# Attention and mixture of experts: TensorE's jobs of a batch in a written order

**Trace summary.** One profiled execution on the slowest core, in us unless ns is written; L12 is line 12 of the kernel. 1 busy time (PEld: TensorE's weight loads), 2 busy tenths in 40 slices (PEclk: granted clock), 3 DMA queues, 4 the chain that ended last, 5 costly groups with the idle time before them and its releaser, 6 DMA issues. The chain is left out here.

```text
span 1198.0 us, 19274 instructions
## 1 busy us (share of the span) xinstructions
PE 1084.6 (91%) x6000; PEld 436.5 (36%) x6000; DVE 912.8 (76%) x1439; ACT 754.5 (63%) x1408; POOL 408.7 (34%) x473
## 2 busy tenths in 40 slices
PE   2699999999999999999999999983999999999998
PEld 1122222222222222222222222222666566566665
DVE  3988888888888888888888888913776776766762
ACT  1178878878787878887878788881434334334332
POOL 4223224332232232332323221001454554555554
PEclk7599999999999999999999999996999999999999
DMA  5254253252451542424415324001223123223231
GB/s 126 68 99 94 73 112 91 62 100 55 99 98 30 104 88 60 100 56 97 100 38 105 85 45 91 11 2 45 98 89 150 79 89 149 79 89 149 80 116 62
DMA packets 69891, 100.67 MB, mean 84 GB/s; under 512 B 9520, under 2 KB 61488, under 8 KB 67760
## 3 DMA queue, kind: packets, MB, share of 16 engines
q1 hardware_dynamic: 68944, 98.86, 32.3%
q10 hardware_dynamic: 864, 0.79, 0.2%
HBM read 69.47 MB, written 30.15 MB: 83 GB/s over the span
## 5 line engine op out<-in xcount | busy, mean ns | idle before, releaser
L498 DVE TENSOR_REDUCE neg_max<-pair_ps 128x2 f32<-128x1024 f32 x512 | 610.0, 1221 | 95.6 <-PE pair_ps L657 93.0
L596 ACT ACTIVATE probs<-ring_ps 128x512 f32<-128x512 f32 x1024 | 545.6, 603 | 121.6 <-PE ring_ps L670 121.6
L670 PE MATMUL ring_ps<-q_rows,k_rows 50*128 50x512 bf16 x1024 | 314.9, 385 | 21.6 <-ACT probs L596 12.3
L657 PE MATMUL pair_ps<-k_rows,q_rows 48*128 48x512 bf16 x1024 | 260.3, 394 | 29.1 <-DVE neg_max L498 25.8
L682 PE MATMUL pv_ps<-probs,v_ext 128*32 128x512 f32 x2048 | 273.6, 606 | 0.7 <-ACT probs L596 0.7
L670 PEld LDWEIGHTS ring_ps<-q_rows,k_rows 50*128 50x128 bf16 x1024 | 78.3, 94 | 374.7 <-ACT probs L596 307.1
L833 POOL TENSOR_TENSOR gate_wgt<-gate_act,route_all 128x512 f32<-128x512 f32 x128 | 165.5, 1301 | 135.3 <-ACT gate_act L987 124.0
L930 DVE TENSOR_TENSOR hidden<-up_ps,gate_wgt 128x512 f32<-128x512 f32 x128 | 88.2, 690 | 106.4 <-POOL gate_wgt L833 100.7
L987 ACT ACTIVATE gate_act<-gate_ps 128x512 f32<-128x512 f32 x128 | 76.7, 599 | 132.7 <-PE gate_ps L1003 129.4
L1010 PE MATMUL y_ps<-hidden,w_down 128*128 128x512 f32 x256 | 130.5, 592 | 0.5 <-DVE hidden L930 0.5
L432 POOL CAST max_split<-neg_max 128x32 bf16<-128x32 f32 x32 | 6.8, 211 | 253.5 <-DVE neg_max L498 253.5
(11 more groups left out here) (110 smaller groups left out, 1035.3 us busy)
## 6 DMA issues: line engine op xcount, KB each, us to landing
route_all<-route_scratch SPq DMA_DIRECT2D x16, 2048.0 KB, 6.9
q_scratch<-q_split SPq DMA_DIRECT2D x96, 128.0 KB, 2.4
q_rows<-q_scratch SPq DMA_DIRECT2D x64, 192.0 KB, 5.3
k_rows<-k_scratch SPq DMA_DIRECT2D x64, 192.0 KB, 5.9
k_scratch<-k_split SPq DMA_DIRECT2D x90, 128.0 KB, 2.4
xin<-n_L_attn_embeddings_dram SPq DMA_DIRECT2D x16, 256.0 KB, 8.9
x_all<-n_L_attn_embeddings_dram SPq DMA_DIRECT2D x16, 256.0 KB, 8.6
out_dram<-out_sb SPq DMA_DIRECT2D x16, 256.0 KB, 2.4
```

What stands on the lines that cost most here:

```text
L498: nc.vector.reduce_max(neg_max[:, half, :, pair, t], pair_of(("max", b, n)), AX.X, negate=True).then_inc(pair_taken, 1)
L596: nc.scalar.activation(probs[:, u % 2, j], slot(("score", b, GH * u + j)), ACT.Exp, scale=SCALE).then_inc(probs_done, 1)
L657: last = nc.tensor.matmul(pair_of(("max", b, n))[:, r], q_rows[b % 2][rows, half * HALF + pair, t * 128:(t + 1) * 128], k_rows[b % 2][rows ...
L670: nc.tensor.matmul(slot(("score", b, GH * u + j)), k_rows[b % 2][rows, pair, t * 128:(t + 1) * 128], q_rows[b % 2][rows, pair, :], start=T ...
```

**Timings so far.**

- time, median of 3 runs: 1200.43 us (1200.4 to 1201.43)
- the profiled execution: 1199.73 us, its span 1198.0 us
- busy over the span: TensorE: 1084.6 us (91%)
- VectorE: 912.8 us (76%)
- ScalarE: 754.5 us (63%)
- GpSimd: 408.7 us (34%)

**Computes.**

```python
def _L0_attn_ref(embeddings, w_qkv):
    ...
    scores = jnp.einsum('bnqd,bnkd->bnqk', q, k) / jnp.sqrt(jnp.float32(h))
    probs = jax.nn.softmax(scores, axis=-1)
    ctx = jnp.einsum('bnqk,bnkd->bnqd', probs, v)
    out = jnp.transpose(ctx, (0, 2, 1, 3)).reshape(b, s, h)
    return out
...
x = x + _L0_attn_ref(_layernorm(x, axis=-1), L0_attn_w_qkv)
x = x + _L0_ffn_ref(_layernorm(x, axis=-1), L0_ffn_gate_w, L0_ffn_gate_up_proj, L0_ffn_down_proj)
```

**Change tried.** A batch's 16 units get one written line each: the jobs of TensorE in order. `s0` to `s3` are the scores, `m0` and `m1` the two pairs for maxima, `w` the weighing; `take` and `out...` are ScalarE's copies out of PSUM, `stats` is VectorE's. A `-` moves a job to the line after its own unit, a `+` to the line before. All loops of TensorE, VectorE and ScalarE, and the numbering of the buffers, go through this one list. Also, the two matmuls of a pair are issued with the row half first that the score issued last didn't use.

```diff
-    T_STATS, T_X, T_Q, T_K, T_V = -LEAD - 20, -LEAD - 17, -LEAD - 13, -LEAD - 8, -LEAD - 4
-    T_SPLIT = tuple(-LEAD + 8 * (half + 1) for half in range(2))
-    T_MAXT = tuple(t + 1 for t in T_SPLIT)
-    T_TAKE, T_CTX = 4, 6
+    ORDER = (
+        "s0 s1 s2 take3 m0 w stats s3",
+        "s0 v m1- s1 m0 outv s2 w s3",
+        "s0 turn3 s1 m1- s2 s3 m0",
+        "s0 w- s1 s2 m1- w s3 m0",
+        "s0 m1- s1 s2 w take0 m0 s3 x outx outmaxT1 m1 maxT1",
+        "s0 s1 m0 s2 w s3 m1",
+        "s0 m0 s1 s2 w s3",
+        "s0 m1- q m0 outq s1 s2 m1 w s3",
+        "s0 turn0 s1 s2 m0 s3 take1 m1 w",
+        "s0 s1 m0 s2 w s3 m1",
+        "s0 m0 s1 s2 w s3",
+        "s0 turn1- s1 m1- s2 w s3",
+        "s0 m0- s1 outk m1- k s2 m0 s3 take2 w",
+        "s0 m1- s1 outmaxT0 maxT0 m0 w s2 s3 turn2+",
+        "s0 m1- s1 m0 s2 s3 w",
+        "s0 m1- s1 s2 m0 s3 w m1",
+    )
+
+    BATCH_OF = {"stats": 2, "x": 2, "q": 2, "k": 2, "v": 1, "maxT0": 1, "maxT1": 0}
+
+    JOBS = []
+    for u, line in enumerate(ORDER):
+        for word in line.split():
+            name = word.rstrip("+-")
+            JOBS.append((u + word.count("+") - word.count("-"), name))
...
+    def jobs():
+
+        for period in range(-2, B + 1):
+            for u, name in JOBS:
+                g = UNITS * period + u
+                if name[0] == "s" and name[1:].isdigit() and 0 <= g < UNITS * B:
+                    yield "score", g // UNITS, GH * (g % UNITS) + int(name[1:])
+                elif name[0] == "m" and name[1:].isdigit() and 0 <= g + LEAD < UNITS * B:
+                    yield "max", (g + LEAD) // UNITS, 2 * ((g + LEAD) % UNITS) + int(name[1:])
+                elif name == "w" and 0 <= g - 1 < UNITS * B:
+                    yield "weigh", (g - 1) // UNITS, (g - 1) % UNITS
+                elif name[:4] in ("take", "turn"):
+                    grp = int(name[4:])
+                    b = (g - NT * (grp + 1)) // UNITS
+                    if 0 <= b < B:
+                        yield name[:4], b, grp
+                elif name in BATCH_OF or name[:3] == "out":
+                    side = name[3:] if name[:3] == "out" else name
+                    b = period + BATCH_OF[side]
+                    if 0 <= b < B:
+                        half = int(side[4:]) if side[:4] == "maxT" else 0
+                        yield ("out" if name[:3] == "out" else "") + (side[:4] if side[:4] == "maxT" else side), b, half
...
-    def side_jobs(g):
-
-        found = []
-        for kind, offset in (("x", T_X), ("q", T_Q), ("k", T_K), ("v", T_V)):
-            if batch_at(g, offset) is not None:
-                found.append((kind, batch_at(g, offset), 0))
-        for half in range(2):
-            if batch_at(g, T_MAXT[half]) is not None:
-                found.append(("maxT", batch_at(g, T_MAXT[half]), half))
-        return found
-
-    def contexts(g):
-
-        return [(batch_at(g, T_CTX + NT * grp), grp) for grp in range(NG) if batch_at(g, T_CTX + NT * grp) is not None]
-
-    ring = []
-    for g in range(BEGIN, END):
-        b, u = unit_at(g)
-        if b is not None:
-            ring += [("score", b, GH * u + j) for j in range(GH)]
-        ring += side_jobs(g)
-    ring_at = {job: n for n, job in enumerate(ring)}
-
-    pairs = []
-    for g in range(BEGIN, END):
-        pairs += [("ctx", b, grp) for b, grp in contexts(g)]
-        b, u = unit_at(g, -LEAD)
-        if b is not None:
-            pairs += [("max", b, 2 * u), ("max", b, 2 * u + 1)]
...
+    SIDES = ("x", "q", "k", "v", "maxT")
+    ring_at = {job: n for n, job in enumerate(job for job in jobs() if job[0] == "score" or job[0] in SIDES)}
+    ring = list(ring_at)
+    pair_at = {job: n for n, job in enumerate(job for job in jobs() if job[0] in ("max", "turn"))}
+
+    halves_of, newest = {}, 1
+    for kind, b, k in jobs():
+        if kind == "score":
+            newest = k % 2
+        elif kind == "max":
+            halves_of[kind, b, k] = (1 - newest, newest)
+        elif kind in SIDES or kind in ("weigh", "turn"):
+            newest = 1
...
-                    for r in range(2):
+                    for r in halves_of["max", b, n]:
                         rows = slice(64 * r, 64 * r + STACK)
                         last = nc.tensor.matmul(pair_of(("max", b, n))[:, r],
...
                 pe.wait_ge(w_qk_done, 1)
-                for g in range(BEGIN, END):
-                    b, u = unit_at(g)
-                    bm, um = unit_at(g, -LEAD)
-                    bw, uw = unit_at(g, 1)
-                    if b is not None:
-                        score(b, u, 0)
-                        score(b, u, 1)
-                    for bc, grp in contexts(g):
-                        turn_context(bc, grp)
-                    if bm is not None:
-                        score_for_max(bm, 2 * um)
-                    if b is not None:
-                        score(b, u, 2)
-                    if bw is not None:
-                        weigh(bw, uw)
-                    if b is not None:
-                        score(b, u, 3)
-                    if bm is not None:
-                        score_for_max(bm, 2 * um + 1)
-                    for job in side_jobs(g):
-                        fill_side(*job)
+                for kind, b, k in jobs():
+                    if kind == "score":
+                        score(b, k // GH, k % GH)
+                    if kind == "max":
+                        score_for_max(b, k)
+                    if kind == "weigh":
+                        weigh(b, k)
+                    if kind == "turn":
+                        turn_context(b, k)
+                    if kind in SIDES:
+                        fill_side(kind, b, k)
+
 
 
         with ExitStack() as two:
...
```

More of the change, by code:

```diff
@@ L101, in attention_moe_kernel, with unit_of @@
+    def unit_of(name):
+        return next(u for u, other in JOBS if other == name) - UNITS * BATCH_OF[name]
+    T_STATS, T_Q, T_K = unit_of("stats"), unit_of("q"), unit_of("k")
+    T_SPLIT = tuple(unit_of(f"maxT{half}") - 1 for half in range(2))
     T_LOAD_X = T_STATS - 13
@@ L103, in attention_moe_kernel @@
     T_ROWS = (T_PUT_K, -UNITS)
-    T_SHIFT = tuple(t + 1 for t in T_MAXT)
+    T_SHIFT = tuple(unit_of(f"maxT{half}") + 1 for half in range(2))
     T_LOAD_X1, T_X1 = 1, UNITS + 4
     T_WEIGHTS = UNITS + 2
-    BEGIN, END = T_STATS, UNITS * (B - 1) + T_CTX + UNITS + 2
+    BEGIN, END = T_STATS, UNITS * B + 10
     def batch_at(g, offset):
@@ L112, in batch_at @@
         return b if rest == 0 and 0 <= b < B else None
-    def unit_at(g, offset=0):
-        b, u = divmod(g - offset, UNITS)
-        return (b, u) if 0 <= b < B else (None, None)
-    def side_jobs(g):
-        found = []
-        for kind, offset in (("x", T_X), ("q", T_Q), ("k", T_K), ("v", T_V)):
-            if batch_at(g, offset) is not None:
-                found.append((kind, batch_at(g, offset), 0))
-        for half in range(2):
-            if batch_at(g, T_MAXT[half]) is not None:
-                found.append(("maxT", batch_at(g, T_MAXT[half]), half))
-        return found
-    def contexts(g):
-        return [(batch_at(g, T_CTX + NT * grp), grp) for grp in range(NG) if batch_at(g, T_CTX + NT * grp) is not None]
-    ring = []
-    for g in range(BEGIN, END):
-        b, u = unit_at(g)
-        if b is not None:
-            ring += [("score", b, GH * u + j) for j in range(GH)]
-        ring += side_jobs(g)
-    ring_at = {job: n for n, job in enumerate(ring)}
-    pairs = []
-    for g in range(BEGIN, END):
-        pairs += [("ctx", b, grp) for b, grp in contexts(g)]
-        b, u = unit_at(g, -LEAD)
-        if b is not None:
-            pairs += [("max", b, 2 * u), ("max", b, 2 * u + 1)]
-    pair_at = {job: n for n, job in enumerate(pairs)}
+    SIDES = ("x", "q", "k", "v", "maxT")
[10 more added lines that the diff above has]
+            newest = 1
     x_v = x.rearrange("b (t p) h -> b p t h", p=128)
@@ L445, in _ @@
                         pool.wait_ge(x_all_in[b % 2], 16 * (b // 2 + 1))
-                        pool.wait_ge(pair_taken, pair_at["ctx", b, NG - 1] + 1)
+                        pool.wait_ge(pair_taken, pair_at["turn", b, NG - 1] + 1)
                         here = x_all[:, b * S:(b + 1) * S]
@@ L476, in normal_ctx @@
                 def normal_ctx(b, grp):
-                    n = pair_at["ctx", b, grp]
-                    view = pair_of(("ctx", b, grp))[:, 0].rearrange("p (t j i) -> p t j i", t=NT, j=GH)
+                    n = pair_at["turn", b, grp]
+                    view = pair_of(("turn", b, grp))[:, 0].rearrange("p (t j i) -> p t j i", t=NT, j=GH)
                     dve.wait_ge(pair_ready, n + 1)
@@ L510, in split_first @@
                     nc.vector.tensor_tensor(parts[:, 2], rest[:], parts[:, 1], ALU.subtract).then_inc(lo_done, 1)
-                for g in range(BEGIN, END):
-                    b = batch_at(g, T_STATS)
-                    if b is not None:
```

(43 more changed lines are left out.)

**Estimate beforehand.** VectorE, badly fed by TensorE, was taken to bound the attention stage, with at most 6.4 x 16 = 102 us of idle time to win. Expected gain 16 x 3.4 = 54 us: 1200.4 - 54 = 1146 us, range 1124 to 1180.

**Outcome.** Faster: a run takes 5.3% less time than it did.

The kernel after takes 1137.05 us (median of 4 runs, 1134.81 to 1137.9) against 1200.41 us before, a ratio of 0.9468 (95% interval 0.9451 to 0.9484): 63.4 us less. The profiled execution's span is 1133.0 us, against 1198.0.

The account below looks back on a forecast made before the run.

Parts of the forecast that it names:

- Where the time would come from: Attention stage, sixteen batches every 47.45 us: all 54 us saved lies on the path; the second stage isn't touched.
- How much of VectorE's idle time would go: Attention stage: a bit over half of VectorE's 6.4 us idle a batch goes, 3.4 us a batch, 16 x 3.4 = 54 us.
- VectorE sets the pace, and TensorE merely feeds it badly: Attention stage: VectorE, busy 41.0 us of a batch, sets the pace; nearly all its 6.4 us idle awaits TensorE's score pairs.
- The gap of 0.83 us in VectorE's work, laid to the k projection and the transposed maxima: VectorE's reductions in attention: TensorE's side jobs open gaps, 0.83 us behind the k projection and the transposed maxima.
- TensorE's floor of 38.7 us a batch: TensorE in attention: 1.97 us a unit, 31.5 a batch, with about 7.2 us of side jobs makes 38.7.
- More matmuls of different row halves side by side: TensorE's pairs in attention: the change sets two matmuls of different row halves beside each other more often; no separate size given.
- The strongest way to a slower kernel: Attention: a pair or weighing written too early blocks TensorE; 1 us a batch lost makes 1216 us; slower has chance 0.09.

**Why the prediction was right, and where it was not.**

The forecast was 1146 us in a range of 1124 to 1180; 1137.05 us was measured.

The main cause of the gain: TensorE takes its jobs in order, and the written order places pairs and weighings round the side jobs so that it stands less before a job that isn't ready. With pairs and weighings alone put back at their old places, 58.0 of the 63.4 us were gone. What held the old order is a loop of 2.39 us through the ring of three slots: with four scores between two weighings, the last needs the slot of the first, and so waits for that one's exponential, and the next weighing stands behind it. The old order put four scores into every stretch between two weighings. The new one takes eight of a batch's 64 scores out of the stretches without a side job or turned context (32 scores in 19.5 us became 24 in 14.9 us) and puts them into stretches with one, which take 28.0 us a batch after 28.1. The loop itself is not removed: four stretches a batch still hold four scores and take 2.39 us, after six before. VectorE was a second limit of the same length, two reductions of 1.195 us a unit. With the side jobs at their new places but pairs and weighings at their old ones the kernel took 1195.0 us; from there, moving the weighings alone gave 1173.4 us, the pairs alone 1171.6 us, both 1137.05 us. With pairs and weighings new and the side jobs back at their old places it took 1173.5 us.

- **Where the time would come from** (the attention stage, all of it on the path, the second stage untouched): right. The sixteen batches' weighings span 683.0 us instead of 749.0, and the experts' stage keeps its 349 us.
- **How much of VectorE's idle time would go** (3.4 of 6.4 us a batch, 54 us in all): right in kind, too small. The idle time fell by 3.8 us a batch, to 2.6, and VectorE's busy time also fell, from 41.0 to 40.35 us a batch (403.54 x 32 / 320), as reductions that follow each other directly overlap a little and fewer of them stood alone. Together that is 4.45 us a batch in the window; over all sixteen batches the weighings' span fell by 66.0 us, or 4.1 a batch, and the kernel lost 63.4 us.
- **VectorE sets the pace, and TensorE merely feeds it badly**: this step failed. With the reductions halved in the old order the kernel still took 1177 us and a unit without a side job still 2.39 us. In its place stands the loop through ScalarE and the ring: with the exponentials halved as well, the unit without a side job fell to 2.18 us and the kernel to 1141 us, though TensorE's matmuls and their order were the same. In the new order, too, halved reductions took only 4.4 us off the sixteen batches (683.0 to 678.6 us). The prediction set ScalarE aside by its busy time of 38.1 us a batch; what counted was how long a ring slot stays occupied, which no busy share shows. It was a matter of luck that the same order also got round the missing limit.
- **The gap of 0.83 us in VectorE's work, laid to the k projection and the transposed maxima**: misread in part. The reduction behind the projection waited 0.37 us. The 0.83 us came one pair later: the third score had to wait for its ring slot until ScalarE had copied k out of it (it started at 431.08 us), then came the weighing at 431.39 us and only then the pair, at 432.40 us; the transposed maxima came after it, at 432.93 us. So this gap already pointed to a ring slot that ScalarE had to empty.
- **TensorE's floor of 38.7 us a batch**: not reached and no guide to the outcome. With the reductions halved in the new order the batches still take 678.6 / 16 = 42.4 us. Of its terms, the 7.2 us of side jobs were worked out with a row for the k projection alone (1.12 us). TensorE's waits for ring slots are part of the rest: the four stretches of 2.39 us are still there.
- **More matmuls of different row halves side by side**: no effect. With the old rule for the halves, which reverses 14 of 32 pairs a batch, the kernel took 1137.3 us.
- **The strongest way to a slower kernel** (a job written too early blocks an engine, 1216 us): did not come, in no arrangement tried. The blocking itself is real. The Trainium skill, "PSUM — Partial Sum Buffer", section "Engine vs sequencer instructions", says that ScalarE, VectorE and GpSimd take their queues strictly in order and that TensorE's matmuls start in program order, while a weight load may overlap matmuls under way. The trace agrees: in the order before, behind a turned context, a pair waited for its buffer until 422.43 us and kept back the score behind it until 422.65 us, although that score's ring slot had been free since 421.53 us (420.93 + 0.60, the end of its exponential).

TensorE's busy share would have misled: it was busy for 410.6 of 430 us before and did 10% more batches in the same time afterwards, when it was busy for 424.6. The Trainium skill, "Perfetto Trace Analysis", section "Identifying the Most-Contended Engine", warns that matmul occupancy is no good measure of how near a kernel is to its limit, since matmuls are pipelined; these numbers agree.

What stays open: how the gain of the pairs' places divides between VectorE's feeding and TensorE's own waits for a buffer; how the 36 us that the side jobs' places are worth divide between the limits; and what a deeper ring would bring. A fourth slot was not tried. In the old order it could have started the weighing of a unit without a side job at most 0.37 us earlier (436.93 instead of 437.30 us), as that weighing also multiplies the last exponential's result.

**What to carry to other kernels.**

Where engines hand a few buffers round, write down the loop from one buffer's filling to its next filling, with everything that stands between in the in-order queue, and ask how many fillings lie between two long jobs; here three went through a ring of three without a wait, and the fourth did not. Compare the loop's length with the time of the busiest engine; here both were 2.39 us a unit. Before pricing an order by one engine's idle time, take that engine's work away in thought or on the chip: if the time stays, there is a second lock. Side jobs (transposes and projections), feeding jobs (the pairs) and long jobs (the weighings) have to be placed together. The side jobs' places alone were worth 5.4 us; on top of them the weighings' alone 21.6 and the pairs' alone 23.4 us; all together 63.4.

**What the runs showed of the hardware.**

The order of the two row halves within a pair of overlapping matmuls makes no difference, even right behind a score of the same half: a stretch of two scores and a pair between weighings took 1.54 us one way and 1.53 us the other. Reductions of 128x1024 from PSUM take 1.22 us each, but eight in a row took 9.42 us, 1.18 us each.
